# Fewer pauses and fewer short scatters on GpSimd, and part of one layer's scatter issued a layer earlier, in a four-layer graph network

## The diff under test

Four edits.

1. In `powers` the last block of each group is two transfers of 128 rows instead of eight of 32. Its 256 rows are loaded by SP into a tile of their own, `tail`, once for each round. So a round has 7 x (12 x 8 + 2) = 686 scatters, where it had 728.
2. `BURST` is 6, where it was 4: a round has 114 rests, where it had 181.
3. In conv, SP also writes the inverses to DRAM and loads them as `type_rows`, and POOL scatters the first 26 of their 91 blocks behind conv's own scatters, with a rest ahead of every second one. The first relate pass skips these 26 blocks: there POOL issues a rest and the loads of `first` alone.
4. The collection of the last group, in both relate passes, has no rests.

```diff
-BURST, CALM_BURST, RESTS = 4, 2, 10
+BURST, CALM_BURST, RESTS = 6, 2, 10
+EARLY_BLOCKS = 26
+def sends(block):
+    return 2 if block % B_BLOCKS == B_BLOCKS - 1 else 8
...
 # powers, SP
+            sp.dma_start(tail[:], node_rows[CUT:ROWS].rearrange("(s p) d -> p s d", p=P)).then_inc(tail_in, 16)
...
+                sp.wait_ge(y_in, r * 32 + 64)
+                sp.sem_inc(tail_free, 1)
+                sp.wait_ge(blocks_ready, r * SPREAD_BLOCKS + SPREAD_BLOCKS)
+                sp.dma_start(tail[:], node_rows[CUT:ROWS].rearrange("(s p) d -> p s d", p=P)).then_inc(tail_in, 16)
             sp.wait_ge(y_in, 32 * (rounds + 1))
+            sp.wait_ge(tail_in, 16 * (rounds + 1))
...
 # powers, POOL
-                    for a in range(8):
-                        if (block * 8 + a) % BURST == 0 and block + a:
+                    if block == B_BLOCKS - 1:
+                        pool.wait_ge(tail_in, r * 16 + 16)
+                    for a in range(sends(block)):
+                        many = sent(range(block)) + a
+                        if many % BURST == 0 and many:
...
+                        if sends(block) == 8:
+                            to, rows = at_start[:, k, a, i:i + 1], g.by_b[:, k, a * D:(a + 1) * D]
+                        else:
+                            to, rows = tail_at[:, a, i:i + 1], tail[:, a, :]
...
 # conv, SP, behind the loads of by_b
+                sp.dma_start(by_hi(inverses.rows), inverses.values[:]).then_inc(types_out, 16)
+                sp.wait_ge(types_out, 16)
+                for lanes, ks, dram in g.rows(inverses.rows, T):
+                    sp.dma_start(type_rows[lanes, ks], dram).then_inc(types_in, 16)
...
 # conv, POOL, behind the last landed()
+                for block in range(EARLY_BLOCKS):
...
+                    for a in range(8):
+                        if (block * 8 + a) % CALM_BURST == 0 and block + a:
+                            rest(pool, still, rested, rests + rests_upto(block, a, CALM_BURST), gate)
+                        pool.indirect_dma_start(inverses.filled, ...
+                pool.wait_ge(types_spread, 16 * 8 * EARLY_BLOCKS)
...
 # relate, POOL
-                    for a in range(8):
-                        if (block * 8 + a) % CALM_BURST == 0 and block + a:
+                    for a in range(8 if block >= EARLY_BLOCKS else 0):
+                        if a % CALM_BURST == 0:
...
+                    if block < EARLY_BLOCKS and first_turns(block) > first_turns(block - 1):
+                        rests += 1
+                        rest(pool, still, rested, rests, gate)
...
-                    if h % CALM_BURST == 0:
+                    if h % CALM_BURST == 0 and g < GROUPS - 1:
```

More of the change, by code:

```diff
@@ L1487, in rest @@
 def rest(pool, still, rested, count, gate):
-    for k in range(RESTS):
+    for k in range(still.shape[1]):
         ins = pool.memset(still[:, k:k + 1], 0.0)
@@ L1501, in rests_upto, with sent @@
     return (block * 8 + a) // burst
+CUT = B_ALL // P * P * 8
+assert ROWS - CUT == 2 * P
+def sends(block):
+    return 2 if block % B_BLOCKS == B_BLOCKS - 1 else 8
+def sent(blocks):
+    return sum(sends(b) for b in blocks)
 def by_hi(dram):
@@ L1739, in expanded_sums @@
         at_start = s.sb("at_start", [P, B_BLOCKS, 8, T], I32)
+        if inverses is not None:
+            type_rows = s.sb("type_rows", [P, B_BLOCKS, 8 * T])
+            types_out, types_in, types_spread = s.sem("types_out"), s.sem("types_in"), s.sem("types_spread")
         given = s.sb("given", [P, G_RING, TURN, D])
@@ L1864, in _ @@
             landed(SPREAD_BLOCKS - 1)
+            if inverses is not None:
+                rests = rests_upto(SPREAD_BLOCKS, -1, CALM_BURST)
+                pool.wait_ge(types_in, 32)
+                pool.sem_inc(gate, 1)
+                for block in range(EARLY_BLOCKS):
+                    i, k = block // B_BLOCKS, block % B_BLOCKS
+                    n = min(P, B_ALL - k * P)
+                    for a in range(8):
+                        if (block * 8 + a) % CALM_BURST == 0 and block + a:
+                            rest(pool, still, rested, rests + rests_upto(block, a, CALM_BURST), gate)
+                        pool.indirect_dma_start(inverses.filled, bass.IndirectOffsetOnAxis(at_start[0:n, k, a, i:i + 1], 0),
+                                                type_rows[0:n, k, a * T:(a + 1) * T], None).then_inc(types_spread, 16)
+                pool.wait_ge(types_spread, 16 * 8 * EARLY_BLOCKS)
         @block.scalar
@@ L2540, in landed @@
                     half = block % 2
-                    pool.wait_ge(spread_out[half], 16 * 8 * (block // 2 + 1))
+                    if block >= EARLY_BLOCKS:
+                        pool.wait_ge(spread_out[half], 16 * 8 * len(range(EARLY_BLOCKS + half, block + 1, 2)))
                     pool.sem_inc(blocks_ready, 1)
@@ L2547, in landed @@
                         pool.sem_inc(firsts_ready, count)
+                rests = 0
                 for block in range(SPREAD_BLOCKS):
@@ L2563, in _ @@
                 landed(SPREAD_BLOCKS - 1)
-            rests = rests_upto(SPREAD_BLOCKS, -1, CALM_BURST) if count_types else 0
+            if not count_types:
+                rests = 0
             for g in range(GROUPS):
```

24 lines of the change are left out of this document (15 added, 9 removed).

## What the kernel has to compute

```
h = relu(layernorm(x)); x = x + y4,  y_{t+1}[src] += w * y_t[dst]        # layer 0: four rounds
h = relu(layernorm(x)); x = x + sum_e hat(e) * (h[dst] @ W1)             # layer 1: "conv"
h = relu(layernorm(x)); x = x + log_softmax(rgcn(relu(rgcn(h))))         # layer 2: two "relate" passes
     rgcn: out[dst] += (h[src] @ W[type]) / count[dst, type], + h @ root + b
h = relu(layernorm(x)); x = x + update(h, sum_e silu(h[dst], attr) @ W)  # layer 3: "message"
```

## Where the time went without the edit

| what | us |
|---|---|
| median of three runs | 18782.5 |
| profiled execution: its time / the span of its instructions | 18798.8 / 18797.0 |
| layer 0, second of four rounds: first scatter to the next round's first | 4355.0 to 5935.0 |
| conv: first scatter, last scatter, last PSUM transpose | 9152.4, 10804.4, 11253.1 |
| relate, first pass: first scatter, last collection added | 11329.2, 14003.4 |
| relate, second pass: last collection added | 16383.1 |

### Its profile

One profiled execution on the slowest core, in us unless ns is written; L12 is line 12 of the kernel. 1 busy time (PEld: TensorE's weight loads), 2 busy tenths in 40 slices (PEclk: granted clock), 3 DMA queues, 4 the chain that ended last, 5 costly groups with the idle time before them and its releaser, 6 DMA issues. The chain is left out here.

```text
span 18797.0 us, 353555 instructions
## 1 busy us (share of the span) xinstructions
PE 15061.3 (80%) x83251; PEld 13368.1 (71%) x83252; DVE 14607.7 (78%) x36172; ACT 11866.0 (63%) x23181; POOL 10732.2 (57%) x33516
## 2 busy tenths in 40 slices
PE   0158828887887888788699988999919999689997
PEld 0058828887887888788688885777607777489996
DVE  4845557777777777777699997999808888689997
ACT  2000027776776777677577777888718888567775
POOL 0468837775775775777477706666652243477720
PEclk9555559998998999899899998999959999899998
DMA  7611120000000000000111112222201122111111
GB/s 226 122 28 39 39 75 23 22 22 22 22 22 22 22 22 23 21 22 23 31 31 31 31 24 64 70 70 72 66 18 60 64 66 65 42 31 30 30 27 17
DMA packets 1258063, 826.18 MB, mean 44 GB/s; under 512 B 863939, under 2 KB 1202983, under 8 KB 1250343
## 3 DMA queue, kind: packets, MB, share of 16 engines
q1 hardware_dynamic: 865126, 670.89, 12.9%
q0 software_dynamic: 274432, 117.81, 3.5%
q10 hardware_dynamic: 118080, 33.61, 1.0%
HBM read 586.84 MB, written 234.66 MB: 44 GB/s over the span
## 5 line engine op out<-in xcount | busy, mean ns | idle before, releaser
L1534 PE MATMUL powers_sums<-powers_b_hot,powers_spread 128*128 128x224 f32 x26400 | 5269.3, 364 | 1047.1 <-DVE powers_b_hot L1515 1000.9
L1534 PEld LDWEIGHTS powers_sums<-powers_b_hot,powers_spread 128*128 128x128 f32 x26400 | 5160.7, 197 | 1158.0 <-issue 1114.1
L1619 POOL DMA_INDIRECT filled<-powers_by_b,powers_at_start x2912 | 3548.1, 1218 | 1918.7 <-issue 865.3
L2299 PE MATMUL relate_got<-relate_hot,relate_table 112*128 112x512 f32 (+1 forms) x10560 | 3076.9, 434 | 68.9 <-ACT relate_hot L2261 68.9
L1529 ACT ACTIVATE powers_b_hot<-powers_away,ones 128x672 f32<-128x672 f32 x2640 | 1981.8, 753 | 1600.3 <-PE powers_sums L1534 1393.6
L1523 ACT ACTIVATE powers_away<-wide,powers_minus_b 128x224 f32<-128x224 f32 x6600 | 2719.2, 472 | 117.4 <-ACT powers_minus_b L1687 37.6
L2299 PEld LDWEIGHTS relate_got<-relate_hot,relate_table 112*128 112x128 f32 x10560 | 1697.6, 191 | 1340.9 <-issue 1269.1
L1512 DVE TENSOR_TENSOR powers_spread<-powers_a_hot,powers_message 128x640 f32<-128x640 f32 x2640 | 2157.8, 817 | 233.7 <-PE powers_sums L1534 138.8
L2261 ACT ACTIVATE relate_hot<-relate_away,ones 112x1280 f32<-112x1280 bf16 x1320 | 1799.4, 1363 | 508.1 <-PE relate_got L2299 453.7
L1515 DVE TENSOR_SCALAR powers_b_hot<-wide,powers_b_val 128x224 f32<-128x224 f32 x6600 | 1940.5, 343 | 0.0
L2314 PE MATMUL relate_mixed<-relate_mix,relate_picked 128*128 128x128 f32 x13200 | 1704.2, 276 | 39.4 <-DVE relate_picked L2363 39.4
(11 more groups left out here) (473 smaller groups left out, 26115.0 us busy)
## 6 DMA issues: line engine op xcount, KB each, us to landing
relate_codes<-pair_rows SPq DMA_DIRECT2D x264, 800.0 KB
powers_given<-filled SPq DMA_DIRECT2D x528, 200.0 KB
rec<-relate_running SPq DMA_DIRECT2D x132, 400.0 KB
filled<-powers_by_b,powers_at_start POOLq DMA_INDIRECT x2912
grouped<-order_blanks POOLq DMA_DIRECT2D x20, 1320.0 KB
filled<-order_blanks SPq DMA_DIRECT2D x20, 1320.0 KB
held_recs<-grouped SPq DMA_DIRECT2D x132, 200.0 KB
conv_given<-filled SPq DMA_DIRECT2D x132, 200.0 KB
```

The lines of the kernel that those rows point to most:

```text
L1534: mm = pe.matmul(gathering.sums[:, bass.ds(group * STRIDE, WINDOW)], spread[:, j].rearrange("p a d -> p (a d)"), b_hot[:, j, :], start=Fal ...
L1619: pool.indirect_dma_start(filled, bass.IndirectOffsetOnAxis(at_start[0:n, k, a, i:i + 1], 0), g.by_b[0:n, k, a * D:(a + 1) * D], None).the ...
L2299: mm = pe.matmul(got[:, n % 2, at:to], table[:, n // SLOTS % 2, half, :], flat[:, at:to], start=half == 0, stop=half == 1, skip_group_chec ...
```

## Measured

Faster: a run takes 3.4% less time than it did.

The changed kernel takes 18163.4 us (median of four runs, 18114.3 to 18191.9), the kernel before 18799.1 in the same series: a ratio of 0.966 (95% interval 0.9634 to 0.9686). It is 636 us faster, where 791 were forecast. 18163.4 us lies at the upper end of the wide range (17870 to 18160), 3 us past it, and outside the narrow one (17900 to 18100); the kernel before, from which the sum started at 18782.5, came out 17 us higher in this series. The profiled execution took 18162.9 us, which lies on the median. One of the four runs with one memset per rest (experiment 6) fell into a slower state of the chip, 18917.9 us, and isn't counted.

What follows compares the result with a forecast made beforehand. POOL was taken to bound layer 0's rounds, DVE conv, and PE then POOL the first relate pass. -400 + 3 + 15 - 365 - 44 = -791 from 18782.5 gave 17990 us; ranges 17900 to 18100 (0.70), 17870 to 18160 (eight in ten).

Steps and rivals of the forecast that it cites:

- Layer 0: Four rounds, fewer scatters and rests: 100 us a round, 400 in all, less 3 us for a load at the end.
- the 268 us of waits: Layer 0: DVE waits 27 times in a round for scattered rows, read as POOL's supply being late.
- the turnaround: End of a layer 0 round: POOL idles 114 us until the round is summed and written back; forecast to stay.
- Rival A: Layer 0's rests bought something, so edits there give 30 us a round or less: 18270 us; chance 0.10.
- the row of 3.67 us: Layer 0: one scatter took 3.67 us while DVE scanned, taken to show that DVE's work lengthens scatters.
- Rival C: Layer 0: POOL's denser stream holds DVE up through the shared port lock, at `b_hot` and scans: 19030 us; chance 0.03.
- Conv: Early scatters slow conv by 15 us (bounds 0 to +30); POOL ends 40 us ahead of conv's end.
- Rival D: The 208 scatters moved into conv take 2.5 us each and conv waits some 70 us more: 18060 us; chance 0.05.
- First relate pass: POOL loses 208 scatters and 77 rests, its last collection meets pair 62's store: -365 us, bounds -340 to -380.
- the 398 us in which POOL worked alone: End of the first relate pass before the change, after 2100 us in which PE was busy for 2099.
- Edit 4, second pass: Last collection loses 49 rests of 0.89 us, with PE and DVE through by then: -44 us, bounds -25 to -45.
- The signs that the prediction had named: Profile marks expected after the change, such as rounds near 1480 us and DVE's first relate wait near 42 us.

Runs made afterwards that it cites:

- experiment 6: Kernel of experiment 2 with one memset and its wait per rest everywhere, 18360.4 us; or with sixteen memsets per rest in layer 0 alone, 18204.6 us.
- experiment 3: Changed kernel with a rest per four scatters in layer 0, 18347.6 us; with a rest per twelve, 19589.7 us.
- experiment 5: Changed kernel, pauses before every fourth of the last collection's first 64 gathers: ten memsets unwaited (first pass), one memset with wait (second); 18095.9 us.
- Experiment 8: Kernel of experiment 2 with none of the inverses scattered in conv, their write and load kept there: 18405.6 us.
- experiment 1: Changed kernel with the rests of the last collection put back in both relate passes: 18128.6 us.
- experiment 2: Changed kernel with rests ahead of every fourth of the last collection's first 64 gathers: 18074.9 us, ratio 0.9618; second series 18091.8 us, 0.9611.

## Afterwards

### Why the prediction was right, and where it was short

**Layer 0: right, a little too much.** -359 for -397. Edit 1 alone (experiment 3 with four, against the kernel before) gives 162 us, 41 a round, and edit 2 the other 197, 49 a round. These are differences between single profiled executions, and the changed kernel's is the shortest of eight with a rest per six (5994 to 6041), so each share is uncertain by some 10 us a round. The two make 90 a round for the forecast's 100: POOL's stretch from first to last scatter fell by 88 to 103 us, not 105, since its scatters now take 1.23 to 1.26 us and not 1.21 to 1.23, and the turnaround grew from 114 to about 120. Supply remained the limit, as argued from the 268 us of waits. But that bursts of six still work was not foreseen, only met, and that was luck. The prediction took the rests to be without a use, and bursts of six lie at the edge of where they have one: a rest per twelve, by the same sum 51 us a round better, loses 1427 us. Rival A's "the rests bought something" was the right thought, held against too weak a test. Nor does the row of 3.67 us show what it was taken for: DVE's scans ended 1.4 us into it, and the scatter just before it, of 0.96 us, lay beside the same scans whole. What lengthens scatters was not tested.

**Rival C: its mechanism is not there.** `b_hot` takes 340 ns where it took 345, and a scan 242 ns where it took 243, so DVE wasn't held up. The Trainium skill (SBUF — State Buffer, Who interferes with whom) lets only DVE and GpSimd get in each other's way there. It has PE on ports of its own, and from that alone nothing speaks for a hold-up of PE; the matmul counts of experiment 5 decide, and they show one.

**Conv: right.** +17 for +15, and POOL through 73 us before the end. Rival D is ruled out: the early scatters take 1.18 us each. Experiment 8 confirms the size of edit 3.

**First relate pass: right up to the add, wrong behind it.** The last add came 375 us earlier counted from the layernorm (365 forecast), with DVE's wait at 37 us (42) and pair 62 and POOL meeting. The sum ended there, as the 398 us in which POOL worked alone had suggested. It did not ask what PE does when POOL's chain is 330 us shorter: PE's three last pairs, which had been over 234 us before the last collection began, now fall into it. Of the 375 us 57 are given back behind the add.

**Edit 4, second pass: wrong.** "PE and DVE are through by then" is the step that failed: a rest was priced as POOL's time alone, with nothing for PE. In the profile before PE worked on until 16274, the first 65 of the 171 us of gathers, and this was in sight:

```profile
16273.79 0.36 PE L2330 MATMUL relate_mixed<-ident,relate_carried_in 16*128 16x16 f32 x2 [1.05 <-DVE relate_carried_in L2410]
```

PE and DVE were through before the add only because 49 rests let them. The forecast -44 became +17; in the first pass, too, the edit costs more than it saves, 11 us by experiment 1. With rests as long as PE works (experiment 2) both passes come out within 6 us of what the sum had, once 14 us of rests are put back in each: -357 and -28.

Layer 0's 38, the two passes' 46 and 61, conv's 2 and 8 us ahead of layer 0 make the 155 us that are missing. The signs that the prediction had named were nearly all there: rounds of 1492 to 1500 us for 1480, scatters of 1.23 to 1.26 us, DVE's wait at 37, the collection's end 134 us behind pair 62's store, 125 us of gathers. None of them looked behind the last add, where the two relate passes gave their time back.

### What to carry to other kernels

Pauses between long series of DMAs on one queue can be there for another engine; before they are taken out, look at who still works beside them, and take them out only where nobody does. Look at how closely the DMAs follow on each other, and not at the pauses alone. When a chain is shortened by some hundred microseconds, list what used to be over by the time it ended and now lies beside its last piece. A wait whose named releaser belongs to a finished layer is a sign to go to the program, and see whom that instruction really waits for.

### What the runs showed of the hardware that was not expected

A series of indirect DMAs on GpSimd, 0.94 us each with 0.30 between them, holds TensorE up, though no semaphore lies between the two. It sets in some eight microseconds into the series (after 13163.7, the first delayed starts are at 13172). From then on matmuls come one at a time, 1.4 to 2.8 us apart, and their results reach ACT and DVE up to 37 us late (13253.9 to 13291.3), while DVE's reach PE within 0.2 us (13187.2 to 13187.4). It doesn't depend on the rows that a gather moves (82 matmuls in 65 us with 32 rows, 84 with 128), but on the pauses: 0.52, 0.92 and 1.18 us behind every fourth give 141, 179 to 228, and 307. In layer 0, beside other work on PE, a rest of 1.18 us per four scatters suffices, and one of ten memsets per six leaves 131 to 183 us of waits for issue in 6000.

The traces suggest what the pauses do: they keep POOL from issuing too closely. In all 14 last collections without rests, or with the shorter pauses of experiments 5 and 6, the last late result of PE (ACT or DVE idle and starting over 0.5 us behind the end of the matmul for which it waits) comes 135 to 140 us behind the first gather, whether POOL took 114 us to issue the 98 or 135. That is 1.4 us a gather, an estimate (137 / 98): as if each took that long of something that PE needs too, and a faster series piled up a backlog that PE must sit out. With full rests POOL starts 38 to 45 gathers in 65 us, one every 1.44 us or more, and PE does 286 to 323 matmuls there. In layer 0, too, PE's waits for issue fall as POOL's indirect DMAs, loads of first rows included, move apart in the mean of a round: 1285 us at 1.51, 413 at 1.61, 131 to 183 at 1.67 to 1.68, 24 at 1.70, at most 5 at 1.71 to 1.74. The spacing at which it sets in is another one there than in the collection. No run varied the spacing by itself, so this is argued and not shown.

While PE is held up its granted clock also falls, to a mean of 0.64 in those 65 us against 0.94 to 0.96 (1.00 is 2.4 GHz, 0.50 is 1.2 GHz, the level at which PE stands in the profile when it has been idle).

Which resource the two share stays open. PE's instructions may be fetched late, or its signals sent late, and both would look like this: the trickle of matmuls speaks for the first, the 32 us between PE's last matmul and its two receivers for the second. The trace also keeps the times of semaphore updates: the one that goes with the matmul of 13203.13 stands at 13235.32, and ACT and DVE both start 0.02 us later. So there the lateness lies between PE's matmul, whose end the profile only models, and its signal, not with the receivers. No run here separates the two causes.
